# First expert mixture: second layer turned round in split operands, blocks rounded by ACT, residual as one operation per tile

**Profile.** The page is one execution under the profiler, slowest core; times in us unless marked ns, Lnnn a source line. Parts: engine busy times, 40 slices in busy tenths (PEclk is TensorE's granted clock), DMA queues, the critical chain, the costliest instruction groups (busy, mean ns, idle before and its releaser), DMA issues.

```text
span 547.6 us, 13214 instructions
## 1 busy us (share of the span) xinstructions
PE 469.2 (86%) x4782; PEld 373.8 (68%) x4782; DVE 332.0 (61%) x1170; ACT 266.6 (49%) x707; POOL 195.3 (36%) x305
## 2 busy tenths in 40 slices
PE   5997785999999994799999999854886496999996
PEld 4664774899999994466666666543575276788885
DVE  5577948342121226499898989776493657655555
ACT  2564551744444412487877787727744171313220
POOL 4795833040112031455656656220572301112110
PEclk9999796899999998799999999977999697999999
DMA  9934000010111200011111030000000000011111
GB/s 239 279 70 136 22 4 1 1 38 20 60 36 41 65 31 2 0 40 41 41 41 36 3 97 2 2 1 1 2 1 23 1 0 2 0 30 57 29 38 39
DMA packets 30961, 21.51 MB, mean 39 GB/s; under 512 B 3824, under 2 KB 28864, under 8 KB 30912
## 3 DMA queue, kind: packets, MB, share of 16 engines
q1 hardware_dynamic: 30192, 20.66, 13.6%
q10 hardware_dynamic: 720, 0.20, 0.2%
HBM read 20.33 MB, written 0.52 MB: 38 GB/s over the span
## 4 chain that ended last, share of the span: by engine, by line
PE 55%; DVE 15%; POOL 11%; issue 10%; ACT 7%; DMA 1%; POOLq 0%; SPq 0%; DVEq 0%
PE bank L352 14%; PE bank L1088 10%; PE bank L1364 5%; POOL rstd L489 2%; PE bank L1205 2%; POOL r L655 2%; ACT r L1507 2%; PE bank L777 2%; DVE r L1786 2%; ACT r L1541 2%; DVE r L811 2%; PE bank L1176 2%; DVE h L737 1%; DVE head_max L810 1%; PE bank L1219 1%
## 5 line engine op out<-in xcount | busy, mean ns | idle before, releaser
L352 PE MATMUL bank<-parts 128*128 128x512 f32 x384 | 98.6, 411 | 1.3 <-DVE r L1906 1.0
L352 PEld LDWEIGHTS bank<-parts 128*128 128x128 f32 x384 | 73.4, 197 | 20.2 <-DVE r L1906 4.9
L891 DVE SCALAR_TENSOR_TENSOR kT<-bank,w_token,kT 128x128 f32<-128x128 f32 x120 | 33.8, 344 | 62.8 <-PE bank L1088 52.6
L1471 ACT ACTIVATE r<-bank,b_now 128x512 f32<-128x512 f32 x64 | 43.4, 689 | 45.9 <-PE bank L352 45.8
L1507 ACT ACTIVATE r<-r,e_min 128x257 f32<-128x257 f32 x128 | 63.3, 498 | 4.8 <-DVE e_min L1786 4.6
L1088 PE MATMUL bank<-w,r 128*128 128x128 f32 x512 | 58.6, 275 | 0.0
L1088 PEld LDWEIGHTS bank<-w,r 128*128 128x128 f32 x512 | 58.1, 192 | 0.3
L553 POOL CAST parts<-w 128x512 fp32r<-128x512 f32 x16 | 9.8, 614 | 108.1 <-DMA w<-in_L_ffn_V 41.0
L1786 DVE CUSTOM_DVE_ANT_0 r<-bank,r 128x257 f32<-128x257 f32 x128 | 46.8, 422 | 1.9 <-PE bank L1192 1.0
L489 POOL TENSOR_TENSOR rstd<-var_eps,minus_half 128x4 f32<-128x4 f32 (+1 forms) x14 | 16.8, 1206 | 82.8 <-DVE var_eps L724 64.8
L1583 ACT ACTIVATE r<-bank 128x512 f32<-128x512 f32 x32 | 19.1, 598 | 50.8 <-PE bank L352 50.7
(11 more groups left out here) (330 smaller groups left out, 1006.6 us busy)
## 6 DMA issues: line engine op xcount, KB each, us to landing
r<-in_mask_Bx1x1xS_ik SPq DMA_DIRECT2D x8, 514.0 KB, 3.7
r<-in_ctx SPq DMA_DIRECT2D x8, 512.0 KB, 7.4
w<-in_L_ffn_w SPq DMA_DIRECT2D x16, 256.0 KB, 3.0
r<-in_mask_BxSxS_ik SPq DMA_DIRECT2D x2, 514.0 KB, 6.4
w<-in_L_ffn_W SPq DMA_DIRECT2D x8, 128.0 KB, 2.2
w<-in_L_ffn_V SPq DMA_DIRECT2D x8, 128.0 KB, 2.3
w<-in_L_ffn_W_out SPq DMA_DIRECT2D x8, 128.0 KB, 2.2
x<-in_x SPq DMA_DIRECT2D x1, 512.0 KB, 4.6
```

Source lines behind the costliest of these rows:

```text
L352: i = nc.tensor.matmul(out, w1_part(slot, w)[:, cols_].bitcast(fp32r), gx(x_part(a), g).bitcast(fp32r), start=n == 0, stop=n == 2)
L891: i = nc.vector.scalar_tensor_tensor(moe[:, t, :], bank[4 + g][:, j * P:(j + 1) * P], w_token[:, :, :].rearrange("p e t -> p (e t)")[:, ba ...
L1471: nc.scalar.activation(hidden(slot)[:, c, g * GW:(g + 1) * GW], bank[n % 4][:, :], ACT.Gelu, bias=b1_now[:, slot, c:c + 1]).then_inc(sem(" ...
```

**Timings so far.**

- median of 3 runs: 551.38 us (551.18 to 557.32)
- profiled execution: 549.3 us
- its span: 547.6 us
- mean granted clock of PE: 0.94
- PE / DVE / ACT / POOL busy: 469.2 / 332.0 / 266.6 / 195.3 us
- stage d: about 84 to 217 us of the span

**Task.**

```python
xn = (x - mu) * rsqrt(var + EPS) * ln_g + ln_b         # x is a layer-normed x, and x itself is added behind
abel = gelu(xn @ abel_w + abel_b)
tw, ti = top_k(xn @ gate_w_moe + gate_b_moe, 2);  wdense = softmax(tw) spread over the 8 experts
h   = gelu(einsum('bsd,edf->besf', xn, w1) + b1)        # 8 experts, all tokens, 128 -> 512
eo  = einsum('besf,efd->besd', h, w2) + b2              # 512 -> 128
moe = einsum('besd,bse->bsd', eo, wdense)
nonabel = moe @ rot                                     # rot: product of three matrix exponentials
g = sigmoid(concatenate([abel, nonabel]) @ mix_w + mix_b)
return residual + abel * (1.0 - g) + nonabel * g
```

**Modification.** It concerns stage d, and semaphore names elsewhere (pairs of them are merged, with the counts doubled).

- Second layer: `w2` is the weight operand and the hidden block the moving one, 512 tokens at a time, both as `fp32r` high part and rest, three products per chunk: 24 matmuls per expert. The result has features on the partitions.
- ACT writes the high part of each hidden block behind the next GELU (`round_hidden`); DVE subtracts it to get the rest (`hidden_rest`), in place. POOL splits `w2` (`split_w2`), ahead of the split of the first weights of expert e+2. The parts lie over buffers of other stages (`rounded_in`).
- Since a token is now a column, its weight has to be the same on all partitions: SP stores the transposed token weights to DRAM and reads, per expert, one row back as a broadcast (`load_token_rows`). DVE multiplies the bank by it and adds the product (`add_weighted`). The sum is held turned, so that the transposes at the end and the ACT copy go.
- The bias product is two matmuls of 512 columns.
- Residual: DVE's eight normalisations and POOL's two sums go; DVE computes `x*(1+rstd) - mean*rstd`, one operation per tile, behind the rests of expert 0.
- SP's loads are written out without a loop; POOL begins with stage e's keys only behind the second layer of expert 6; ACT waits for the linear branch's product ahead of `gelu(1, 1)`.

```diff
+            for e in range(2, 4):
+                sp.wait_ge(*nth("d_w1_split", 2 * (e - 1)))
+                sp.dma_start(w1[:, e % 2, :], w1_d(e)).then_inc(sem(f"d_w1_loaded{e % 2}"), 16)
+            sp.wait_ge(sem("d_w_tokenT"), GROUPS)
+            sp.dma_start(token_weights, w_tokenT).then_inc(sem("d_weights_stored"), 16)
+            sp.wait_ge(sem("d_weights_stored"), 16)
+            for e in range(2):
+                load_token_rows(e)
+            for e in range(2, NE):
+                sp.wait_ge(*nth("d_down", 2 * (e - 1)))
+                sp.dma_start(w2[:, e % 2, :, :], w2_d(e)).then_inc(sem(f"d_w2_loaded{e % 2}"), 16)
+                sp.wait_ge(*nth("d_acc", 2 * e if e > 2 else 2))
+                load_token_rows(e)
+                if e + 2 < NE:
+                    sp.wait_ge(*nth("d_w1_split", 2 * (e + 1)))
+                    sp.dma_start(w1[:, e % 2, :], w1_d(e + 2)).then_inc(sem(f"d_w1_loaded{e % 2}"), 16)
...
+            def split_w2(e, slot):
+                wait_alone(gp, f"d_w2_loaded{slot}", 8 * (e - slot) + 16)
+                nc.gpsimd.tensor_copy(w2_part(slot, 0).bitcast(fp32r), w2[:, slot, :, :]).then_inc(sem("d_w2_split"), 1)
+                gp.wait_ge(sem("d_w2_split"), 2 * e + 1)
+                nc.gpsimd.tensor_tensor(w2_part(slot, 1).bitcast(fp32r), w2[:, slot, :, :], w2_part(slot, 0), ALU.subtract).then_inc(sem("d_w2_split"), 1)
...
+            pool_expert(0, 0, True)
+            pool_expert(1, 1, True)
...
+            gp.wait_ge(*nth("d_down", 2 * (NE - 1)))
             nc.gpsimd.memset(e_keep[:, :, NK:EVEN], 0.0)
...
                 if g == 0:
-                    pe.wait_ge(*nth(f"d_w2_loaded{slot}", 8 * (e - slot) + 16))
-                    pe.wait_ge(sem("d_gelu"), 8 * e + 8)
+                    pe.wait_ge(sem("d_w2_split"), 2 * e + 2)
+                pe.wait_ge(sem("d_low"), 8 * e + (7 + g))
                 if not (isinstance(e, int) and e == 0):
                     pe.wait_ge(*nth("d_acc", 2 * e + g + 1))
-                for j in range(TPG):
-                    t = g * TPG + j
-                    for c in range(4):
-                        i = nc.tensor.matmul(bank[4 + g][:, j * P:(j + 1) * P], hidden(slot)[:, c, t * P:(t + 1) * P], w2[:, slot, c, :],
-                                             start=c == 0, stop=c == 3)
+                for c in range(4):
+                    for n, (w, a) in enumerate(((0, 0), (0, 1), (1, 0))):
+                        i = nc.tensor.matmul(bank[4 + g][:, :], w2_part(slot, w)[:, c, :].bitcast(fp32r), d_hidden(slot, a, c, g).bitcast(fp32r),
+                                             start=c == 0 and n == 0, stop=c == 3 and n == 2)
                 i.then_inc(sem("d_down"), 1)
...
+            def round_hidden(e, slot, n):
+                c, g = n // GROUPS, n % GROUPS
+                a_.wait_ge(sem("d_gelu"), 8 * e + (n + 1))
+                nc.scalar.activation(d_hidden(slot, 0, c, g).bitcast(fp32r), hidden(slot)[:, c, g * GW:(g + 1) * GW], ACT.Copy).then_inc(sem("d_high"), 1)
...
+            def hidden_rest(e, slot):
+                for n in range(8):
+                    c, g = n // GROUPS, n % GROUPS
+                    v.wait_ge(sem("d_high"), 8 * e + (n + 1))
+                    nc.vector.tensor_tensor(d_hidden(slot, 1, c, g).bitcast(fp32r), hidden(slot)[:, c, g * GW:(g + 1) * GW], d_hidden(slot, 0, c, g),
+                                            ALU.subtract).then_inc(sem("d_low"), 1)
+
+            def add_weighted(e, slot, g):
+                wait_alone(v, f"d_rows_loaded{slot}", 8 * (e - slot) + 16)
+                v.wait_ge(*nth("d_down", 2 * e + (g + 1)))
+                nc.vector.tensor_tensor(weighted(g), bank[4 + g][:, :], gx(token_rows[slot], g), ALU.mult).then_inc(sem("d_weighted"), 1)
+                v.wait_ge(sem("d_weighted"), 2 * e + (g - 1))
+                v.wait_ge(*nth("d_acc", 2 * e + (g + 1)))
+                nc.vector.tensor_tensor(gx(moeT, g), gx(moeT, g), weighted(g), ALU.add).then_inc(sem("d_acc"), 1)
...
+            hidden_rest(0, 0)
+            means = mean_var[:, :, 0:1].rearrange("p t a -> p (t a)")
+            nc.vector.tensor_tensor(top_p[:, 1, :], means, rstd[:, 0, :], ALU.mult)
+            link(v, "v", nc.vector.tensor_scalar(top_p[:, 0, :], rstd[:, 0, :], 1.0, None, ALU.add))
+            for g in range(GROUPS):
+                for t in range(g * TPG, (g + 1) * TPG):
+                    i = nc.vector.tensor_scalar(x[:, t, :], x[:, t, :], top_p[:, 0, t:t + 1], top_p[:, 1, t:t + 1], ALU.mult, ALU.subtract)
+                i.then_inc(sem("d_x_res"), 1)
+            hidden_rest(1, 1)
+            v.wait_ge(sem("d_rows_loaded0"), 16)
...
-                dve_accumulate(v, "d", e - 1)
-                dve_accumulate(v, "d", e)
+                hidden_rest(e, 0)
+                for g in range(GROUPS):
+                    add_weighted(e - 1, 1, g)
+                hidden_rest(e + 1, 1)
+                for g in range(GROUPS):
+                    add_weighted(e, 0, g)
```

More of the change, by code:

```diff
@@ L31, in perceiver, with rounded_in @@
     with ctx:
+        home = {}
         def sb(name, shape, dt=fp32):
+            home[name] = (nc.sbuf_base + 31) // 32 * 32
             return ctx.enter_context(nc.sbuf_tensor(name, shape, dt))
+        def rounded_in(name, n):
+            return nc.alloc_sbuf_tensor_at(name + "_rounded", [P, n], fp32, offset=home[name])
         sems = {}
@@ L334, in hidden, with d_hidden, w2_part, weighted @@
             return (r3 if slot == 0 else r4)[:, :].rearrange("p (c n) -> p c n", c=4)
+        def d_hidden(slot, part, c, g):
+            return (hidden_high[slot][c] if part == 0 else hidden_low[slot][:, c, :])[:, g * GW:(g + 1) * GW]
+        def w2_part(slot, part):
+            return w2_high[slot] if part == 0 else w2_low[:, slot, :, :]
+        def weighted(g):
+            return gx(mixed, g).rearrange("p t d -> p (t d)")
         def nonabel_p(g, half):
@@ L635, in _, with pool_expert @@
                 pool_rstd(gp, "d", g, 2)
-            for g in range(GROUPS):
-                gp.wait_ge(*nth("d_normed", g + 1))
-                nc.gpsimd.tensor_tensor(gx(x, g), gx(x, g), gx(res, g), ALU.add).then_inc(sem("d_x_res"), 1)
+            def split_w2(e, slot):
[3 more added lines that the diff above has]
+                nc.gpsimd.tensor_tensor(w2_part(slot, 1).bitcast(fp32r), w2[:, slot, :, :], w2_part(slot, 0), ALU.subtract).then_inc(sem("d_w2_split"), 1)
+            def pool_expert(e, slot, more):
+                split_w2(e, slot)
+                if more:
+                    pool_split_w1(gp, "d", e + 2, slot)
+            pool_expert(0, 0, True)
+            pool_expert(1, 1, True)
             for g in range(GROUPS):
@@ L644, in _ @@
                 nc.gpsimd.tensor_tensor(gx(x, g), gx(x, g), gx(abel, g), ALU.add).then_inc(sem("d_x_abel"), 1)
-            pool_split_other_w1(gp, "d")
+            with gp.Fori(1, NE // 2 - 1) as pair_of_experts:
+                for slot in range(2):
+                    pool_expert(2 * pair_of_experts + slot, slot, True)
+            for slot in range(2):
+                pool_expert(NE - 2 + slot, slot, False)
             def prepare_keys(t, slot, b):
@@ L1125, in _ @@
                 pe.wait_ge(sem("d_w_tokenT"), g + 1)
-                for j in range(TPG):
-                    t = g * TPG + j
-                    i = nc.tensor.matmul(bank[6 + g][:, j * P:(j + 1) * P], w_tokenT[:, t * P:(t + 1) * P], b2_rows[:, :], start=True, stop=True)
-                i.then_inc(sem("d_moe_b2"), 1)
+                nc.tensor.matmul(bank[6 + g][:, :], b2_rows[:, :], w_tokenT[:, g * GW:(g + 1) * GW], start=True, stop=True).then_inc(sem("d_moe_b2"), 1)
             with pe.Fori(1, NE // 2) as pair_of_experts:
@@ L1143, in _ @@
             down(NE - 1, 1, 0)
-            pe.wait_ge(sem("pair"), 1)
+            pe.wait_ge(sem("rotation"), 1)
             nc.tensor.matmul(bank[6][:, 0:P], taylorT[:, 0, :], pair[:, :], start=True, stop=True)
@@ L1147, in _ @@
             down(NE - 1, 1, 1)
-            pe.wait_ge(sem("rot"), 1)
+            pe.wait_ge(sem("rotation"), 2)
             nc.tensor.matmul(bank[7][:, P:P + 1], rotT[:, :], cols[:, MIX_B:MIX_B + 1], start=True, stop=True).then_inc(sem("rot_mix_p"), 1)
+            pe.wait_ge(sem("rotation"), 3)
             for g in range(GROUPS):
                 pe.wait_ge(*nth("d_acc", 2 * NE + g + 1))
-                for j in range(TPG):
-                    i = nc.tensor.transpose(bank[3 - g][:, j * P:(j + 1) * P], moe[:, g * TPG + j, :], ident[:, :])
-                i.then_inc(sem("d_moeT_p"), 1)
-            pe.wait_ge(sem("rot_mix"), 1)
-            for g in range(GROUPS):
-                pe.wait_ge(sem("d_moeT"), g + 1)
                 for j in range(TPG):
@@ L1489, in _ @@
                 gelu(e + 1, 1)
-            for g in range(GROUPS):
-                out_of_bank(gx(moeT, g), bank[3 - g][:, :], ("d_moeT_p", g + 1), "d_moeT")
```

(4 more changed lines are left out.)

69 lines of the change are left out of this document (36 added, 33 removed).

**Effect.** New time over old: 0.985, so faster.

The changed kernel takes 542.67 us (median of 4 runs, 541.34 to 544.32) against 551.28 of the kernel before (4 runs, 549.65 to 557.32), a ratio of 0.985 with the 95% interval [0.9811, 0.9889]. The profiled execution of after took 541.79 us with a span of 540.1; the one of before, on which the prediction worked, 549.3 with 547.6. So the two profiles differ by 7.5 us, and the prediction's own sum said 7.2. That the two numbers lie so close is partly luck, as the stretches show.

What follows compares the result with a forecast made beforehand. PE, busy 86% of the span, was taken to bound the loop. Start +2.7, loop -10.2 and tail +0.3 sum to -7.2 us: 549.3 to 542.1, on the median's scale 544.2, rounded 544.0; range 539 to 551.5.

Steps and rivals of the forecast that it cites:

- The loop: Stage d's expert loop: second layer 5.45 us instead of 7.15, turn 23.15 instead of 26.55, 10.2 us less over six second layers.
- 1.215 a block: ACT per hidden block: 0.675 us for a GELU plus 0.54 for a rounding copy, 9.7 us an expert.
- Start: predicted +2.7: Stage d up to the first squaring: squaring starts at 128.2 us instead of 125.54, though 1.96 were saved by then.
- step (c): Start: token weights go to DRAM and back by 125.7 us, DVE's bias sums end at 128.2, the squaring waits for them.
- rival 1: Waits at start and tail don't form: -14.2 us, or -11 with half hidden, 537 to 540 us; chance 0.17.
- a first squaring before 127: Sign at the loop's start: first squaring earlier than 127 us means the waits at start and tail don't form.
- Step (a): Start: POOL's `w2` split beside DVE's four normalisations of the second group costs +1.0 us (between 0 and 1.9).
- Tail: predicted +0.3: Behind the loop: 10.0 us against 9.7 before, with the last second layer waiting 1.5 us for DVE.
- The 0.7 us set aside for contention with the keys: Tail: 0.7 us (0 to 1.9) added because POOL's keys run beside DVE's last sums.
- The keys and masks of stage e cost nothing: Next stage: about 5 us of POOL and load work with 8 before PE asks; nothing, up to 1.5 us without cover.
- rival 3: Loop: DVE and POOL become the bound through contention over SBUF inputs; about 560 us if fully passed on; chance 0.06.
- PE's clock. No cost: New waits of one or two us leave PE mostly busy, so its clock falls nowhere in the stage: 0 us.

Runs made afterwards that it cites:

- two_products: Changed kernel with the third of the second layer's three products left out (16 matmuls an expert, not 24): 538.37 us, 2 runs.
- trip: Changed kernel with SP storing the token weights to DRAM twice, one after the other, before reading the rows: 545.32 us, ratio 0.9907 to the kernel before.
- pool_later: Changed kernel with POOL splitting expert 0's `w2` only after DVE's eight normalisations: 541.6 us, ratio 0.9817 to the kernel before.
- best2: Changed kernel with POOL's later split, DVE's new order at the tail, seven unread matmuls behind the mixture and three in stage e: 536.32 us, ratio 0.9774.
- warm_before: Kernel before with seven unread fp32 matmuls of 512 columns on PE in the gap between stages d and e: 550.64 us, ratio 0.9999.
- residual_only: Kernel before with only the residual part of the change: 551.03 us, ratio 1.001.
- tail: Changed kernel; DVE adds expert 6's first half before expert 7's last two subtractions, last second layer waits for the product alone: 541.75 us, ratio 0.9846.
- after_again: The changed kernel run once more, unchanged: 543.23 us (2 runs), ratio 0.9864 to the kernel before.
- best: Changed kernel with POOL's later split, DVE's new order at the tail and seven unread matmuls behind the mixture: 538.82 us, ratio 0.9797.
- warm_after: Changed kernel with seven unread fp32 matmuls of 512 columns on PE in the gap between stages d and e: 542.09 us, ratio 0.9839.
- pool_more: Changed kernel with POOL making three more unread 128x512 additions per expert, both inputs in SBUF: 553.15 us, ratio 1.0058 to the kernel before.
- round_twice: Changed kernel with ACT making every rounding copy of a hidden block twice, one into an unread buffer: 567.69 us, ratio 1.0308 to the kernel before.

**Why the prediction was right in its total, and where its steps missed.**

**The loop: right, by its mechanism and nearly by its size.** Second layer 5.50 us where 5.45 was said, a turn of 23.3 where 23.15 was said, -9.7 against -10.2. The page's figure of 216 ns a matmul (the Trainium skill, VectorE: DVE Perf Modes, The TRN2 errata) would have made the layer an estimated 5.2 us; the 24 in 5.50 us are 229 ns each, and the row of the first layer had been the better guide. Shown by two_products: from the second turn on, what PE saves arrives in full.

**ACT's price, "1.215 a block": wrong.** The upper part of that sum, 0.675 for a GELU, was read from eight GELUs in 5.41 us. That row mixes two paces. Its first GELUs, whose banks were full, start at 97.95, 98.54 and 99.11, 0.57 to 0.59 apart; the fourth waits for PE, and from there on they follow each other at 0.68 to 0.69, the pace at which PE feeds them (a first layer of 5.45 us has eight blocks). So the average is not ACT's own. Where ACT runs free, the chain of after has 0.58 for a GELU and 0.52 for a copy, start to start, 1.10 a block; two experts took 17.8 us (98.00 to 115.76, where the token-weight copies begin in the timeline below) and not 20.2. This is the mis-sized term behind most of the error of the start.

**Start: predicted +2.7, measured +0.8.** Timeline rows of after, ACT and SP and DVE:

```profile
115.76 1.05 ACT L1432 ACTIVATE r<-bank 8x512 f32<-8x512 f32 x2
...
116.84 0.30 SPq L466 DMA_DIRECT2D token_weights<-r  x1
118.64 0.80 SPq L458 DMA_DIRECT2D r<-token_weights  x2
...
122.51 1.29 DVE L1789 TENSOR_TENSOR aT<-bank,r 128x512 f32<-128x512 f32 x2 [2.96 <-DMA r<-token_weights]
123.71 1.28 DVE L1793 TENSOR_TENSOR aT<-bank,aT 128x512 f32<-128x512 f32 x2
```

The round trip itself was priced nearly rightly (1.8 for the store and 3.9 for the rows, predicted 2.2 and 3.7), but it began 2.8 us earlier than predicted (116.8 instead of 119.6), 1.9 of them since ACT was done earlier and 0.9 since the root was. The rows were there at 122.5 instead of 125.7, the sums end at 125.0, and PE asks at 125.46. So step (c), "the squaring waits for these sums", did not happen; this is rival 1 in its first half, and the prediction's own sign for it, a first squaring before 127, is met. trip shows that the wait was missed by only 0.3 to 0.5 us. Of the 1.9 us by which the start was too dear, 1.3 are this wait (128.2 against PE's own 126.9 in the prediction) and the rest is PE's earlier end: the bias product followed the second layer at 117.87 without the 0.5 us of waiting for ACT that was forecast. Up to the end of expert 1's first layer the forecast held by luck. That layer ended 27.56 us behind the root, 27.58 forecast; the first GELU came 0.4 later than forecast, and the stretch from it to that end was 0.5 shorter. Step (a) had the right mechanism and was too small: the four normalisations took 2.47 us instead of 1.12, +1.35 where +1.0 was taken; pool_later gives it back: 1.38 us at the squaring.

**Tail: predicted +0.3, measured -0.5.** The wait for DVE is there: the earlier trace rows had none, and the timeline of PE in after has 1.00 us of idle time, released by DVE's sum, where 1.5 was said:

```profile
191.12 0.47 PE L1137 MATMUL bank<-qT_rounded,w_bT_rounded 128*128 128x512 f32 x1 [1.00 <-DVE aT L1775]
```

It is shorter because ACT, at 1.10 a block, ends at 188.16. The 0.7 us set aside for contention with the keys did not come: POOL's keys ended at 194.4 us, ahead of the last sum, which took 0.69 us as it does alone. The keys and masks of stage e cost nothing, as forecast: the keys were done over 6 us ahead of PE's first product of that stage (200.86).

**DVE and POOL in the loop: rival 3 rightly held unlikely.** The three groups of DVE in the loop of after (names and shapes, count, busy us, mean ns, idle before) show what rival 3 rested on:

```profile
L1765 DVE TENSOR_TENSOR r_rounded<-r,qT_rounded 128x512 fp32r<-128x512 f32 x6 | 5.0, 867 | 0.5 <-ACT qT_rounded L1509 0.4
L1775 DVE TENSOR_TENSOR aT<-aT,h 128x512 f32<-128x512 f32 x10 | 8.8, 875 | 0.3
L1772 DVE TENSOR_TENSOR h<-bank,r 128x512 f32<-128x512 f32 x11 | 7.5, 681 | 0.0
```

The sum with both inputs in SBUF takes 875 ns on average, the product with one input in PSUM 681. The Trainium skill (SBUF — State Buffer, Who interferes with whom) says that a DVE instruction with two SBUF inputs contends with a POOL instruction that reads SBUF, and one with at most one SBUF input does not, outside DVE's two-port modes; the trace agrees. POOL pays as well: its two sums at 117.47 took 4.46 us, 2.5 before. But the prediction's argument that the waits of DVE absorb it holds, even with twice the POOL work. DVE's time was forecast too low, though: it is busy for 19.30 us of the second turn, 15.6 were said.

**"PE's clock. No cost": wrong, in a place that was not looked at.** Inside stage d it was right. Behind it, the prediction took the remaining 330 us as unchanged. They cost 2.8 us more, 1.7 in stage e and 1.1 from stage f on. The table has all fourteen profiles, for the stretch between the product with the rotation and the root of stage f: the time at half clock, the part of it in which PE was busy, and the length of the stretch, us.

| kernels | at half clock | PE busy in it | length |
|---|---|---|---|
| best2 | 0 | 0 | 150.20 |
| warm_before | 3.4 | 3.1 | 151.46 |
| before, residual_only, tail, trip, two_products | 10.2 | 6.1 to 6.3 | 151.95, 152.20, 152.11, 152.12, 151.82 |
| after, after_again | 13.6 | 8.6, 8.8 | 153.65, 153.36 |
| best, warm_after | 10.2 | 10.0, 9.8 | 153.46, 153.88 |
| pool_more, round_twice | 17.0 | 11.8, 12.2 | 153.79, 153.87 |
| pool_later | 17.0 | 13.4 | 155.42 |

The length goes roughly with the third column rather than with the second: 10.2 us at half clock went with some 152 us where 6.8 of them lie in the gap and PE is busy for 6.3 in all of them, and with more in warm_after and best, where they come later and PE is busy for some 10. (In warm_after they are one piece, 18.8 us behind the product; in best 6.8 us lie 17.9 behind it and 3.4 just ahead of stage f.) Over the 150.20 of best2, each busy us at half clock goes with 0.3 to 0.4 us (3.45 for 8.6 in after, 5.22 for 13.4 in pool_later). Apart from the unread ones the matmuls of that stretch are the same in all, and tail and trip hold the whole change and pay nothing, so the loss is not work that the change moved there. best2, whose gaps are filled, has no half clock and the shortest stretch. Why the half clock comes to 13.6 us in after and 10.2 in tail, whose stages end half a us apart, stays open. The windows under after_again show the same for stage f.

**The sum.** Predicted +2.7-10.2+0.3=-7.2. Measured -0.9+0.8-9.7-0.5+1.7+1.1=-7.5. The total came out by luck: an overpriced start and tail (2.7 us) and a root that came earlier by chance (0.9) made up for a loop gain taken too high (0.5) and a loss behind the stage that no step had (2.8). A forecast with start and tail sized rightly that still left out the clock would have said about -10 (-7.2-2.7).

**What to carry to other kernels.**

An engine's mean time per operation is its own pace only where nothing feeds it more slowly: before taking a duration for a stretch where that engine will be the bound, look whether its operations start at the pace of the producer's blocks. A contention between DVE and POOL is paid only where DVE is on the chain: the same POOL work was free in the loop and cost 4 to 5 us each at its two ends, so look at the ramps of a pipeline too, and not only at its steady state. And price the gaps between stages too: a shift of a few us upstream can change the clock downstream, and a few matmuls that nobody reads, placed in PE's gaps, can be worth more than the last wait removed: ten were, seven alone were not.

**What the runs showed of the hardware that was not expected.**

- **The half clock moved when the gap was filled only in part.** With seven unread matmuls the clock was 0.97 in the first 10 us and 0.51 in the next, where PE was busy for 9.57 us (warm_after); with ten it was 1.00 all through (best2). Against best, which has seven, that profile is 3.3 us shorter there (153.46 to 150.20), the medians 2.5 us (538.82 to 536.32).
- **Its price went by PE's busy time in it, not by its length:** 10.2 us at half clock with PE busy for 6.3 went with a stretch of 151.95 us (before), 10.2 with 9.8 with one of 153.88 (warm_after).
- **Two runs of one kernel differ in it.** 0.73 and 0.91 in the same 10 us of stage f, 0.8 us between the two in what follows.
- **A wait of 3.17 us of PE was followed by twelve matmuls at 455 ns** (pool_more, 198.34), where a wait of 1.00 us (after, 191.12) was followed by twelve in 3.01 us, about 250 each, against 2.77 for the second twelve.
- **DVE ran at 64.32 of 65.00 us beside a PE at 65.00** (pool_more) without costing a tenth of a us per turn; the busy time of DVE then holds what POOL cost it: 9.2 us more than in after for the same work.
- **A store to DRAM and the broadcast back cost no more than the two transfers**: 1.78 and 3.90 us, with 0.02 between them (120.76-118.96-1.78) in the trace of trip.
